# Statistics folded into the projection loop, and a third buffer for the input tiles

### What does this kernel compute?

```python
x = L0_attn_x                                   # (2, 8192, 1024) f32
xn = _layernorm(x, axis=-1)                     # eps 1e-5, no scale
# s: recurrent layer on xn
q, v = xn @ Wq.T, xn @ Wv.T                     # 16 heads of 64
state = p * (v[:, :1] + cumsum(v / p, 1))       # p = decay ** t, v[:, 0] left out of the sum
y = _layernorm(q * state, gamma, beta)
s = (y * silu(xn @ Wg.T)) @ Wo.T
# g: mixture of 8 experts on xn, top 2
h = xn @ W_in + b_in
moe = sum_e route[e] * (relu(h @ W1[e] + b1[e]) @ W2[e] + b2[e])
g = silu(moe @ W_out + b_out)
x = x + s * g
```

### What was edited?

A third buffer is added for `x_stc`, `xn_tmc` and `g_st`, in memory that is free by then. The loop that computed the statistics of all 16 tiles is dropped; `ca_pre` computes a tile's statistics itself, and is called two tiles ahead of its projection instead of one. In the gate loop, loads are issued three tiles ahead and the normalisation is recorded two tiles ahead, as a step of its own at the head of an iteration.

```diff
+    _a, _ = salloc("x_stc2", (128, D), F32, at=HFM_AT + 16384)
+    _a, _ = salloc("xn_tmc2", (128, D), BF16, at=HFM_AT + 20480)
+    _a, _ = salloc("g_st2", (128, D), BF16, at=HFM_AT + 22528)
...
-    for t in range(NT):
-        par = t % 2
+    def ca_pre(t):
+        par = t % 3
         dma("sync", x_stc[par], x_own[t * 128:(t + 1) * 128, :],
             "s_x%d" % par, writes=["x_stc%d" % par])
-        c0, snm = (0, "statsA") if t % 2 == 0 else (16, "statsB")
-        emit_ln(x_stc[par], "x_stc%d" % par, None, None,
+        c0, snm = (0, "statsA") if t % 2 == 0 else (8, "statsR")
+        emit_ln(x_stc[par], "x_stc%d" % par, xn_tmc[par], "xn_tmc%d" % par,
                 stats_all[:, t:t + 1], stats_all[:, 16 + t:17 + t],
-                ("stats_all", "stats_all"), dumC, "dumC", c0=c0, statnm=snm)
-
-    def ca_pre(t):
-        par = t % 2
-        dma("sync", x_stc[par], x_own[t * 128:(t + 1) * 128, :],
-            "s_x%d" % par, writes=["x_stc%d" % par])
-        vop((lambda s, o, t_: (lambda e: e.tensor_scalar(o, s,
-            stats_all[:, t_:t_ + 1], stats_all[:, 16 + t_:17 + t_],
-            ALU.subtract, ALU.mult)))(x_stc[par], xn_tmc[par], t),
-            reads=["x_stc%d" % par, "stats_all"], writes=["xn_tmc%d" % par])
+                ("stats_all", "stats_all"), xn_tmc[par], "xn_tmc%d" % par,
+                c0=c0, statnm=snm)
...
     ca_pre(0)
     ca_pre(1)
+    ca_pre(2)
     ca_project(0)
     for t in range(1, NT):
-        if t + 1 < NT:
-            ca_pre(t + 1)
+        if t + 2 < NT:
+            ca_pre(t + 2)
         ca_project(t)
         ca_scan(t - 1)
...
-    def cb_pre(t):
-        par = t % 2
+    def cb_dma(t):
+        par = t % 3
         dma("sync", x_stc[par], x_own[t * 128:(t + 1) * 128, :],
             "s_x%d" % par, writes=["x_stc%d" % par])
         dma("sync", g_st[par], g_scr[t * 128:(t + 1) * 128, :],
             "s_g%d" % par, reads=["g_scr"], writes=["g_st%d" % par])
+
+    def cb_prets(t):
+        par = t % 3
         vop((lambda s, o, t_: (lambda e: e.tensor_scalar(o, s,
...
-    cb_pre(0)
-    cb_pre(1)
+    cb_dma(0)
+    cb_dma(1)
+    cb_dma(2)
+    cb_prets(0)
+    cb_prets(1)
     cb_xn(0)
     cb_gate(0)
     cb_act(0)
     for t in range(NT):
+        if t + 2 < NT:
+            cb_prets(t + 2)
         if t + 1 < NT:
             cb_xn(t + 1)
         cb_ytp(t)
...
         cb_out(t)
-        if t + 2 < NT:
-            cb_pre(t + 2)
+        if t + 3 < NT:
+            cb_dma(t + 3)
```

More of the change, by code:

```diff
@@ L311, in build_nc @@
     wstage2, _ = salloc("wstage2", (128, 8 * D), BF16, at=HFM_AT)
+    _a, _ = salloc("x_stc2", (128, D), F32, at=HFM_AT + 16384)
+    x_stc.append(_a)
+    _a, _ = salloc("xn_tmc2", (128, D), BF16, at=HFM_AT + 20480)
+    xn_tmc.append(_a)
+    _a, _ = salloc("g_st2", (128, D), BF16, at=HFM_AT + 22528)
+    g_st.append(_a)
     PAIRS = []
@@ L686, in build_nc @@
     dma("gpsimd", wstage2, w_od.transpose([1, 0, 2]), "s_w", writes=["wstage2"])
-    for t in range(NT):
-        par = t % 2
+    def ca_pre(t):
+        par = t % 3
         dma("sync", x_stc[par], x_own[t * 128:(t + 1) * 128, :],
             "s_x%d" % par, writes=["x_stc%d" % par])
-        c0, snm = (0, "statsA") if t % 2 == 0 else (16, "statsB")
-        emit_ln(x_stc[par], "x_stc%d" % par, None, None,
+        c0, snm = (0, "statsA") if t % 2 == 0 else (8, "statsR")
+        emit_ln(x_stc[par], "x_stc%d" % par, xn_tmc[par], "xn_tmc%d" % par,
                 stats_all[:, t:t + 1], stats_all[:, 16 + t:17 + t],
-                ("stats_all", "stats_all"), dumC, "dumC", c0=c0, statnm=snm)
-    def ca_pre(t):
-        par = t % 2
-        dma("sync", x_stc[par], x_own[t * 128:(t + 1) * 128, :],
-            "s_x%d" % par, writes=["x_stc%d" % par])
-        vop((lambda s, o, t_: (lambda e: e.tensor_scalar(o, s,
-            stats_all[:, t_:t_ + 1], stats_all[:, 16 + t_:17 + t_],
-            ALU.subtract, ALU.mult)))(x_stc[par], xn_tmc[par], t),
-            reads=["x_stc%d" % par, "stats_all"], writes=["xn_tmc%d" % par])
+                ("stats_all", "stats_all"), xn_tmc[par], "xn_tmc%d" % par,
+                c0=c0, statnm=snm)
     def ca_project(t):
         par = t % 2
+        par3 = t % 3
         for kc in range(8):
-            tp(xn_tmc[par][:, kc * 128:(kc + 1) * 128],
+            tp(xn_tmc[par3][:, kc * 128:(kc + 1) * 128],
                BANKSBF[0][:, kc * 128:(kc + 1) * 128], identb,
-               reads=["xn_tmc%d" % par, "identb"], writes=[BK[0]])
+               reads=["xn_tmc%d" % par3, "identb"], writes=[BK[0]])
         vop(lambda e: e.tensor_copy(xnfm_cc, BANKSBF[0]),
@@ L824, in cb_xn @@
     def cb_xn(t):
+        par3 = t % 3
         par = t % 2
         for kc in range(8):
-            tp(xn_tmc[par][:, kc * 128:(kc + 1) * 128],
+            tp(xn_tmc[par3][:, kc * 128:(kc + 1) * 128],
                BANKSBF[4][:, kc * 128:(kc + 1) * 128], identb,
-               reads=["xn_tmc%d" % par, "identb"], writes=[BK[4]])
+               reads=["xn_tmc%d" % par3, "identb"], writes=[BK[4]])
         sop((lambda dst: (lambda e: e.activation(dst, BANKSBF[4], AF.Copy)))
@@ L877, in cb_out @@
         vop((lambda o, gp: (lambda e: e.tensor_mul(o, PAIRS[3], gp)))
[L878 to L881, removed]
+            (ob, g_st[par3]),
+            reads=[BK[6], BK[7], "g_st%d" % par3], writes=[onm])
+        vop((lambda o, xb: (lambda e: e.tensor_add(o, o, xb)))(ob, x_stc[par3]),
+            reads=[onm, "x_stc%d" % par3], writes=[onm])
         dma("sync", y_out[t * 128:(t + 1) * 128, :], ob, "s_o%d" % par,
             reads=[onm])
-    cb_pre(0)
-    cb_pre(1)
+    cb_dma(0)
[3 more added lines that the diff above has]
+    cb_prets(1)
     cb_xn(0)
```

### Where does the old version spend its time?

One profiled execution on the slowest core, in us unless ns is written; L12 is line 12 of the kernel. 1 busy time (PEld: TensorE's weight loads), 2 busy tenths in 40 slices (PEclk: granted clock), 3 DMA queues, 4 the chain that ended last, 5 costly groups with the idle time before them and its releaser, 6 DMA issues.

```text
span 5412.6 us, 50231 instructions; the slowest of 8 cores (5381.9 to 5412.6 us)
## 1 busy us (share of the span) xinstructions
PE 4362.2 (81%) x20934; PEld 2031.0 (38%) x20934; DVE 604.0 (11%) x803; ACT 966.6 (18%) x1421; POOL 162.8 (3%) x294
## 2 busy tenths in 40 slices
PE   1024497999999999998897999999999996377755
PEld 0001243444444444443343444444444442254422
DVE  1033300000000000000000000000000001233312
ACT  0045420211202112020202020110202111311111
POOL 0000000000000000000000000000000000000000
PEclk9985598999999999998998999999999997676777
DMA  8952467657414324143516142241523412500011
GB/s 115 121 114 88 90 93 109 86 124 98 112 45 92 85 41 109 34 99 48 97 21 108 39 102 79 47 102 24 125 74 51 98 20 55 121 24 26 23 62 66
DMA packets 138687, 414.63 MB, mean 77 GB/s; under 512 B 9553, under 2 KB 9942, under 8 KB 136928
## 3 DMA queue, kind: packets, MB, share of 16 engines
q0 software_dynamic: 64592, 234.93, 28.7%
q1 hardware_dynamic: 73872, 176.49, 10.4%
HBM read 633.73 MB, written 62.91 MB: 129 GB/s over the span
## 4 chain that ended last, share of the span: by engine, by line
PE 75%; DMA 13%; DVE 4%; ACT 3%; issue 3%; another core or an unknown queue 1%; DVEq 0%; SPq 0%; ACTq 0%; POOLq 0%; POOL 0%
PE pp L334 74%; DMA w1sl<-w1h 4%; DMA pre_st<-x_pre 3%; DMA x_stc<-x_own 2%; PE pp L340 1%; DMA w2sb<-w2d 1%; DMA g_scr<-g_stage 1%; DMA woutb<-w_outd 1%; DVE prexn L413 1%; DVE A_acc L429 1%; DMA wvnat<-w_vd 0%; ACT mid L580 0%; ACT dumA L398 0%; ACT dumA L395 0%
## 5 line engine op out<-in xcount | busy, mean ns | idle before, releaser
L334 PE MATMUL pp<-hfm,w1sl 128*128 128x512 bf16 x8192 | 1806.0, 383 | 129.6 <-DMA w1sl<-w1h 126.3
L334 PE MATMUL pp<-w2sb,mid 128*128 128x512 bf16 x8192 | 1770.7, 379 | 23.5 <-ACT mid L580 23.5
L334 PEld LDWEIGHTS pp<-hfm,w1sl 128*128 128x128 bf16 x8192 | 806.4, 99 | 1127.7 <-issue 188.7
L334 PEld LDWEIGHTS pp<-w2sb,mid 128*128 128x128 bf16 x8192 | 800.4, 98 | 993.7 <-issue 30.9
L580 ACT ACTIVATE mid<-pp,b1pm 128x1024 bf16<-128x1024 f32 x512 | 570.1, 1113 | 2969.0 <-PE pp L334 2969.0
L599 DVE SCALAR_TENSOR_TENSOR moe_tm<-pp,route,moe_tm 128x1024 bf16<-128x1024 f32 x128 | 164.3, 1283 | 3559.4 <-PE pp L334 3559.4
L334 PE MATMUL pp<-prexn,w0b 128*16 128x512 bf16 x96 | 48.6, 608 | 348.3 <-DVE prexn L413 344.2
L334 PE MATMUL pp<-wT,xnfm_cc 128*128 128x512 bf16 x768 | 233.6, 476 | 86.1 <-DVE xnfm_cc L712 78.4
L328 POOL DMA_DIRECT2D w1sl<-w1h x256 | 135.5, 529 | 3117.3 <-PE pp L334 3076.1
L340 PE MATMUL pp<-identb,xn_tmc 128*128 128x128 bf16 x256 | 31.5, 299 | 197.0 <-DVE xn_tmc L819 129.0
L334 PEld LDWEIGHTS pp<-wT,xnfm_cc 128*128 128x128 bf16 x768 | 88.0, 117 | 224.2 <-issue 177.4
(11 more groups left out here) (149 smaller groups left out, 1117.0 us busy)
## 6 DMA issues: line engine op xcount, KB each, us to landing
w1sl<-w1h POOLq DMA_DIRECT2D x256, 512.0 KB, 5.2
w2sb<-w_bf SPq DMA_DIRECT2D x48, 2048.0 KB, 15.9
w_bf<-w2d POOLq DMA_DIRECT2D x6, 8192.0 KB, 80.8
w2sb<-w2d POOLq DMA_DIRECT2D x16, 2048.0 KB, 25.2
pre_st<-x_pre SPq DMA_DIRECT2D x48, 512.0 KB, 3.7
x_stc<-x_own SPq DMA_DIRECT2D x48, 512.0 KB, 4.1
x_st<-x_own SPq DMA_DIRECT2D x16, 512.0 KB, 4.5
y_out<-out_sb SPq DMA_DIRECT2D x16, 512.0 KB, 3.0
```

The lines of the kernel that those rows point to most:

```text
L334: (lambda l, r, o, b, e2: (lambda e: e.matmul(o, l, r, start=b, stop=e2)))
```

### How fast was the old version?

| | us |
|---|---|
| median of 3 executions | 6025.11 |
| lowest, highest | 5412.1, 6081.15 |
| profiled execution, its own time | 5414.19 |
| its span, slowest core | 5412.6 |
| spans of the eight cores | 5381.9 to 5412.6 |
| TensorE matmul busy | 4362.2 (81%) |
| ScalarE busy | 966.6 (18%) |
| VectorE busy | 604.0 (11%) |

### What did the forecast say?

Only the last 800 us change, where TensorE waits on statistics, the copy of xnfm_cc and the gate loop's load chain. Sum: 5412 - 58 + 20 - 127 = 5247 us; predicted 5245 us, range 5195 to 5300.

### Did it help?

Faster: a run takes 3.2% less time than it did.

The kernel became faster: the ratio of its time to that of the kernel before is 0.9676, 95% interval 0.9642 to 0.971. The profiled execution before took 5414.19 us; after the change the kernel took 5238.41 to 5246.32 us. In some executions of either kernel the cores of one die, or of both, run at a lower granted clock throughout and take longer, so all times here are of executions without that, except the profiled one after the change, in which cores 0 to 3 ran so and which is therefore read on cores 4 to 7, mostly on core 5, against core 5 of the kernel before (5409.2 us).

A forecast was written before the change was run, and what follows sets the result against it.

The forecast's parts named there:

- The statistics loop goes: Ahead of the first projection: TensorE's wait of 68 us falls to about 10 us, saving 58 us.
- In the projection loop the statistics delay the copy of xnfm_cc: Projection loop: the copy TensorE awaits comes 1.45 us later a tile, 14 times, 20 us lost.
- The gate loop loses 14 waits of 9.1 us: Gate loop: with a third buffer transposes start at once after the matmuls, saving 127 us.
- The 20 us that the clock could add: Gate loop: if denser work raises the granted clock from 0.75, some 20 us more could go; not summed.
- VectorE's ring: Gate loop: multiply, add, load, normalise, multiply take about 9.5 us, below TensorE's 11 us of work.
- The rival: Gate loop gains 3 us a tile, projection loop loses 4: 5368 us; chance of ending within 2% 0.08.

The follow-up runs named there:

- the statistics part alone: The whole change with the gate loop put back to two buffers as before; against the kernel before: ratio 0.9955 (0.9939 to 0.9971), 5377.01 us at best.

### Why was the prediction right, and where its terms were not?

The forecast was 5245 us, faster; the kernel took 5238 to 5246 us. The main cause is the gate loop. There every tile used to wait about 9 us of TensorE's time for both output operations, then the load of x into a buffer that they had only just released, then the normalisation. With a third buffer, and the normalisation of a later tile recorded ahead of the output operations instead of behind them, that chain runs under the matmuls. With this part of the change alone the kernel took 0.9722 (0.9693 to 0.9752) of the time before, and the gate loop 161 us instead of 310.

- *The statistics loop goes: 58 us.* Right. On core 5 the stretch between the last transposes and the first projection fell from 71.0 to 10.9 us, 60.1 us. That three tiles stand ahead of the first copy showed as a wait of 7.17 us.
- *In the projection loop the statistics delay the copy of xnfm_cc, for which TensorE waits, by 1.45 us a tile: 20 us lost.* The mechanism was right and the wait a little too long: it went from 5.31 to 6.57 us in most tiles, and TensorE's idle time in the loop from 77.5 to 92.4 us, 14.9 us more. The term was mis-sized, since the loop lost 43 us on this core (374.2 to 417.0), and 33 us in the median of the kernel with the statistics part alone. The step that failed was to charge a wait on TensorE only its own length. The granted clock of the loop fell from 0.70 to 0.64, and the same matmuls took 28 us more. With one VectorE operation of 1.28 us a tile added to the kernel before, which delays the copy and leaves ScalarE's work and the loads alone, the loop went from 374 to 408 us in the median; on core 5 16 us of waiting cost 40 us. And with the change's statistics kept but the copy taken first, the wait was 4.6 us and the loop 366 us. So it is the place of the statistics ahead of the copy that costs, and not ScalarE's work. How much the clock adds to a wait differs by core: with the same wait of 6.6 us, tiles took 24.1 us at a clock of 0.72 or 27.3 us at 0.63, and what decides between the two is not shown.
- *The gate loop loses 14 waits of 9.1 us: 127 us.* Right in kind, too small as the loop's gain: 148 us in the median with this part alone, 150 on core 5. Of the idle time 116 us went (145 to 28.6), somewhat less than the term. The 20 us that the clock could add were named but kept out of the sum; what came was 35 us, by which the busy time of the matmuls fell as the clock rose from 0.76 to 0.98.
- *VectorE's ring stays below TensorE's work.* The ring, in which VectorE multiplies, adds, waits for the load, normalises and multiplies again, was held to be 9.5 us against 11. With the clock up, TensorE's work is no longer 11: tiles take 8.8 to 11.7 us, half of them under 9.4, and in 8 of them the transposes wait for the normalisation, 8.7 us in all and 1.9 at most. Ring and engine are now about even.
- *The rival: the load of x stays on the ring that TensorE waits for, and the gate loop gains only 3 us a tile.* It did not come: the load still keeps VectorE for 5.25 us, but TensorE is busy through it. With the third buffer and the normalisation in its old place, the loop took 220.5 us, so 89 us come from the buffer and the rest from the place.

So the total came out as closely as it did by luck in part: on core 5 the projection loop lost 23 us more than its term and the gate loop gained 23 us more than its own. Both errors come from leaving the clock out of the sum (28 us more busy time in one loop, 35 us less in the other), each softened by waits that came out smaller than the term (15 us for 20, 116 for 127).

The Trainium skill has the same frame: in "TensorE: Matmul & The Clock Gate", section "What's actually happening", it says "the default state is throttled, and activity releases the throttle". This case's rows agree in the mean of a loop: 0.64 with waits of 6.6 us a tile, 0.98 where hardly any are left. In the same page of the Trainium skill, section "Wait — 56ns, not 53.3ns?", back-to-back matmuls of 512 columns are put at 426.7 ns cold (1.2 GHz) and 215.7 ns warm (2.4 GHz). The trace agrees nearly: after the wait, the first weight loads of a projection tile stand 0.42 to 0.43 us apart, and 16 gate matmuls take 3.61 us, 0.226 each. The Trainium skill's page "DMA: Bandwidth & Descriptors", in "Rules for kernel authors", says to issue a transfer early and wait for it late; the third buffer is what made that possible here, and it alone took 89 us out of the gate loop.

### What carries over to other kernels?

Price a wait on TensorE by its length and by the clock of the matmuls around it, and give the second term a wide range. Between stretches of 17 to 21 us of matmuls, a wait of 6.5 instead of 5.3 us a tile cost about twice the difference in the median, and from little more than once to two and a half times on single cores. In the gate loop, taking 116 us of waits away paid back 150 us; in the projection loop, a wait of 4.6 instead of 5.3 us paid back only itself. In a kernel whose engines run in recorded order, look at what stands ahead of the one small operation that TensorE waits for, and record work for later tiles behind it: moving one call brought nearly another 1% (a ratio of 0.9595 instead of 0.9676). When a load waits for a buffer, follow the ring through who releases it; one more buffer takes the load out, and the order of what follows it is a second, separate gain.

### What did the runs show of the hardware?

The mean granted clock of a loop reacts to small differences in waiting. 1.2 us more of waiting in a tile of 23.5 to 25 us took it from 0.70 to 0.65 on core 5; with 4.6 us instead of 5.3 it stayed at 0.69. In the gate loop, waits of about 3.7 us a tile left 0.88, waits of about 9 us 0.76, and almost none 0.97 to 0.98. Behind such a mean stand tiles of a few lengths: with waits of 6.5 to 6.6 us, tiles of the projection loop took 24.1 us at a clock of 0.72 or 27.3 us at 0.63, and some a length between. The cores of one execution differ in how many they have: with the statistics part alone, eight cores doing the same work took 401.6 us (6 tiles of 27.3) to 419.7 us (12 of them) for that loop, while the gate loop with the normalisation late took 220.5 to 220.6 us on all. What decides which length a tile takes was not tried.
